# Second attention: the division by the softmax sums moved behind the product with the values

### What is the reference?

```python
def _attn(q, k, v):
    s = jnp.einsum('bhqd,bhkd->bhqk', q, k) * SCALE
    p = jax.nn.softmax(s, axis=-1)
    return jnp.einsum('bhqk,bhkd->bhqd', p, v)
...
q = _ln((x @ Wq + bq).reshape(b, s1, H, HD), qn_w, qn_b)      # H = 16 heads of HD = 32
...
ctx = _attn(qT, k.transpose(0, 2, 1, 3), v.transpose(0, 2, 1, 3))
ctx_dca = _attn(qT, k_dca.transpose(0, 2, 1, 3), v_dca.transpose(0, 2, 1, 3))
...
ctx = ctx + DCA_WEIGHT * ctx_dca
return ctx @ Wo + bo
```

### What does the change do?

The weights of the 240 columns are no longer divided. POOL computes the ratio of the two sums (sum of the 240 columns times the inverse of the sum of the 16) and multiplies only the 16 columns by it, so that one factor, the inverse of the 240 columns' sum, is left for the whole row. That factor is applied behind the product with the values, where the heads lie along the partitions and the queries along the columns. To bring the inverse sums into this layout, PE multiplies, for each of the 4 heads of a group and each half of the queries, a column of inverse sums spread over 32 columns with the identity, into the free half of the bank `avb` (8 matmuls per group). ACT copies this half to `inv_f`, DVE multiplies it with the product into `ot_f`, and POOL makes the high part (an addition of zeros) and the low part from `ot_f`; for the last group ACT and DVE do that.

```diff
--- before.py
+++ after.py
@@ -1789,6 +1789,7 @@
         ff_var, ff_rstd = sb("ff_var", [P, 2, 4]), sb("ff_rstd", [P, 2, 4])
         between = sb("between", [P, 40])
         pt = sb("pt", [P, 2, HG, 2, S])
+        inv_f, ot_f, ratio, zeros = sb("inv_f", [P, S]), sb("ot_f", [P, S]), sb("ratio", [P, 4, 4]), sb("zeros", [P, S])
         ff_raw = x2.rearrange("p b t d -> p (b t) d")
 
         sc = turned.rearrange("p (a b) s -> p a b s", a=2)
@@ -1809,6 +1810,7 @@
         s_ready, s_max, s_bias, d_done, d_summed, e_done, r_done, p_done = (
             sem("s_ready"), sem("s_max"), sem("s_bias"), sem("d_done"), sem("d_summed"), sem("e_done"), sem("r_done"), sem("p_done"))
         t_ready, pt_done, av_ready, ot_hid, ot_lod = sem("t_ready"), sem("pt_done"), sem("av_ready"), sem("ot_hid"), sem("ot_lod")
+        ratio_done, inv_done, ot_done, zeros_set = sem("ratio_done"), sem("inv_done"), sem("ot_done"), sem("zeros_set")
 
         ff_loaded, ff_x_loaded, ring_loaded = sem("ff_loaded"), [sem("ff_x_loaded0"), sem("ff_x_loaded1")], sem("ring_loaded")
         ff_hid, ff_lod, ff_stat, ff_root, ff_xn = sem("ff_hid"), sem("ff_lod"), sem("ff_stat"), sem("ff_root"), sem("ff_xn")
@@ -1997,7 +1999,7 @@
 
             def last_out(i, bb, use, groups):
                 out, t = last_room[use][:], int(use[1]) * P
-                pe.wait_ge(ot_lod, GROUPS * (B - 1) + groups[-1] + 2)
+                pe.wait_ge(ot_lod, GROUPS * (B - 1) + groups[-1] + 1)
                 if groups[0] == 0:
                     pe.wait_ge(taken["o1"], B - 1)
                     pe.wait_ge(taken["qk"], GROUPS * B)
@@ -2021,7 +2023,7 @@
                     last = half == 1
                 elif use[0] == "o":
                     if half == 0:
-                        pe.wait_ge(ot_lod, GROUPS * (b + 1) + 1)
+                        pe.wait_ge(ot_lod, GROUPS * (b + 1))
                     for g in range(half * GROUPS // 2, (half + 1) * GROUPS // 2):
                         mm = three(out, ot_hi[:, bb % 2, g, t:t + P], ot_lo[:, bb % 2, g, t:t + P], wo_hi[:, g], wo_lo[:, g], g == 0, g == GROUPS - 1)
                     last = half == 1
@@ -2069,7 +2071,8 @@
 
             def turn_p(i, n, j):
                 head = 2 * (LOOP * i + n) + j
-                pe.wait_ge(p_done, head + 1)
+                if j == 0:
+                    pe.wait_ge(p_done, LOOP * i + n + 1)
                 pe.wait_ge(pt_done, head + 1)
                 out = ptb[:].rearrange("p (k s) -> p k s", k=2)
                 for k in range(2):
@@ -2081,14 +2084,19 @@
                 group = 2 * GROUPS * i + g
                 bb, at = divmod(g, GROUPS)
                 pe.wait_ge(pt_done, HG * group + HG + 1)
-                pe.wait_ge(ot_lod, group + 1)
+                pe.wait_ge(ot_done, group + 1)
                 if at == 0:
                     pe.wait_ge(taken["v0"], 2 * i + bb + 1)
                     pe.wait_ge(taken["v1"], 2 * i + bb + 1)
                 for k in range(2):
                     for j in range(HG):
                         h = at * HG + j
-                        mm = nc.tensor.matmul(avb[j * HD:(j + 1) * HD, 0:S], v[:, bb % 2, k, h * HD:(h + 1) * HD], pt[:, g % 2, j, k], start=k == 0, stop=k == 1)
+                        nc.tensor.matmul(avb[j * HD:(j + 1) * HD, 0:S], v[:, bb % 2, k, h * HD:(h + 1) * HD], pt[:, g % 2, j, k], start=k == 0, stop=k == 1)
+                first = 2 * (g % 2)
+                for t in range(2):
+                    for j in range(HG):
+                        at = 2 * (j % 2) + t
+                        mm = nc.tensor.matmul(avb[j * HD:(j + 1) * HD, S + t * P:S + (t + 1) * P], rinv[:, first + j // 2, 1, at:at + 1].to_broadcast([P, HD]), ident[:], start=True, stop=True)
                 mm.then_inc(av_ready, 1)
 
             def project_dca(m):
@@ -2216,7 +2224,7 @@
                     if pair(i, u - 4):
                         g = (u - 4) // 2
                         act.wait_ge(av_ready, 2 * GROUPS * i + g + 1)
-                        nc.scalar.copy(ot_hi[:, g // GROUPS % 2, g % GROUPS], avb[:, 0:S]).then_inc(ot_hid, 1)
+                        nc.scalar.copy(inv_f[:], avb[:, S:]).then_inc(inv_done, 1)
                     if pair(i, u):
                         exps(i, u, 1)
                 else:
@@ -2232,6 +2240,9 @@
                         act.wait_ge(ready[use], 2 * i + bb + 1)
                         nc.scalar.copy(xt_hi[:, 2 * j:2 * j + 2], room(use)[:].rearrange("p (c s) -> p c s", c=2)).then_inc(xt_hid, 1)
                 past = LOOP * i + u - (B * PAIRS - 1)
+                if past == 3:
+                    act.wait_ge(ot_done, GROUPS * B + 1)
+                    nc.scalar.copy(ot_hi[:, (B - 1) % 2, GROUPS - 1], ot_f[:]).then_inc(ot_hid, 1)
                 if past in (-5, -4):
                     split_ahead(past + 5)
                 if past in (0, 1):
@@ -2248,6 +2259,14 @@
         def _(pool):
             T = nc.gpsimd.tensor_tensor
             nc.gpsimd.memset(power[:], -0.5).then_inc(power_set, 1)
+
+            def split_out(i, g):
+                N = 2 * GROUPS * i + g
+                hi, lo = (w[:, g // GROUPS % 2, g % GROUPS] for w in (ot_hi, ot_lo))
+                pool.wait_ge(ot_done, N + 2)
+                T(hi, ot_f[:], zeros[:], ALU.add).then_inc(ot_hid, 1)
+                pool.wait_ge(ot_hid, N + 1)
+                T(lo, ot_f[:], hi.bitcast(F32), ALU.subtract).then_inc(ot_lod, 1)
 
             def gather(i, bb, n):
                 b = 2 * i + bb
@@ -2266,15 +2285,20 @@
             def step(i, u):
                 for bb, n in due(i, u, "gather"):
                     gather(i, bb, n)
+                if u == FIRST:
+                    nc.gpsimd.memset(zeros[:], 0.0).then_inc(zeros_set, 1)
                 if u == -2:
                     pool.wait_ge(bias_done, 1)
+                    pool.wait_ge(zeros_set, 1)
+                if u % 2 and pair(i, u - 5) and pair(i, u - 3):
+                    split_out(i, (u - 5) // 2)
                 if pair(i, u - 1):
                     n = u - 1
                     pool.wait_ge(r_done, LOOP * i + n + 1)
-                    p, r = prob[:, n % 4], rinv[:, n % 4]
-                    T(p[:, :, :, 0:DCA], p[:, :, :, 0:DCA], r[:, 0].rearrange("p (h t) -> p h t", h=2).unsqueeze(3).to_broadcast([P, 2, 2, DCA]), ALU.mult)
-                    for j in range(2):
-                        T(p[:, j, :, DCA:], p[:, j, :, DCA:], r[:, 1, 2 * j:2 * j + 2].unsqueeze(2).to_broadcast([P, 2, S - DCA]), ALU.mult).then_inc(p_done, 1)
+                    p, r = prob[:, n % 4], ratio[:, n % 4]
+                    T(r, rsum[:, n % 4, 1], rinv[:, n % 4, 0], ALU.mult).then_inc(ratio_done, 1)
+                    pool.wait_ge(ratio_done, LOOP * i + n + 1)
+                    T(p[:, :, :, 0:DCA], p[:, :, :, 0:DCA], r.rearrange("p (h t) -> p h t", h=2).unsqueeze(3).to_broadcast([P, 2, 2, DCA]), ALU.mult).then_inc(p_done, 1)
                 for bb, in due(i, u, "root"):
                     b = 2 * i + bb
                     pool.wait_ge(stat_done, 2 * b + 2)
@@ -2316,7 +2340,7 @@
             V.memset(credit[:, 1:2], 0.0).then_inc(x_kept[1], 32)
             V.memset(credit[:, 2:3], 0.0).then_inc(e_done, 2)
             V.memset(credit[:, 3:4], 0.0).then_inc(pt_done, 1)
-            V.memset(credit[:, 4:5], 0.0).then_inc(ot_lod, 1)
+            V.memset(credit[:, 4:5], 0.0).then_inc(ot_done, 1)
             V.memset(hsum[:], 0.0).then_inc(hsum_done, 1)
 
             def center_keys(rows, n):
@@ -2501,6 +2525,8 @@
                 if pair(i, u - 1):
                     dve.wait_ge(e_done, LOOP * i + n + 3)
                     dve.wait_ge(d_summed, LOOP * i + n + 1)
+                    if pair(i, n - 4):
+                        dve.wait_ge(av_ready, 2 * GROUPS * i + (n - 4) // 2 + 1)
                     V.reciprocal(rinv[:, n % 4], rsum[:, n % 4]).then_inc(r_done, 1)
                 for bb, in due(i, u, "stats"):
                     aggregate(i, bb)
@@ -2534,11 +2560,16 @@
                                     nmax[:, n % 2, 0].unsqueeze(2).to_broadcast([P, 4, DCA]), ALU.add).then_inc(s_bias, 1)
                 if u % 2 == 0 and pair(i, u - 4):
                     g = (u - 4) // 2
-                    dve.wait_ge(ot_hid, 2 * GROUPS * i + g + 1)
-                    low(ot_lo[:, g // GROUPS % 2, g % GROUPS], avb[:, 0:S], ot_hi[:, g // GROUPS % 2, g % GROUPS]).then_inc(ot_lod, 1)
+                    if pair(i, u - 6):
+                        dve.wait_ge(ot_lod, 2 * GROUPS * i + g)
+                    dve.wait_ge(inv_done, 2 * GROUPS * i + g + 1)
+                    V.tensor_tensor(ot_f[:], avb[:, 0:S], inv_f[:], ALU.mult).then_inc(ot_done, 1)
                 if u in (-7, -3):
                     take_dca((u + 7) // 4)
                 past = LOOP * i + u - (B * PAIRS - 1)
+                if past == 3:
+                    dve.wait_ge(ot_hid, GROUPS * B)
```

(1 more changed line is left out.)

### What does the profiler show before the change?

One profiled execution on the slowest core, in us unless ns is written; L12 is line 12 of the kernel. 1 busy time (PEld: TensorE's weight loads), 2 busy tenths in 40 slices (PEclk: granted clock), 3 DMA queues, 4 the chain that ended last, 5 costly groups with the idle time before them and its releaser, 6 DMA issues. The chain is left out here.

```text
span 3544.4 us, 66282 instructions
## 1 busy us (share of the span) xinstructions
PE 3464.4 (98%) x22490; PEld 3000.9 (85%) x22490; DVE 2313.4 (65%) x5703; ACT 1866.7 (53%) x4822; POOL 1339.6 (38%) x1345
## 2 busy tenths in 40 slices
PE   9999999999999999899999998899999989999999
PEld 8999999999999999799999996667777668888887
DVE  6666666656666666576767778787777754545543
ACT  5555555554444444455555554787777743333332
POOL 3222222332333322254544554777777640202020
PEclk9999999999999999899999999999999999999999
DMA  4566666535666665577767764222222245344341
GB/s 166 188 237 236 236 238 237 167 98 189 236 236 233 230 235 167 184 272 251 261 250 261 259 247 143 68 89 67 64 70 64 73 128 160 110 129 126 112 131 48
DMA packets 430862, 611.00 MB, mean 172 GB/s; under 512 B 95120, under 2 KB 226320, under 8 KB 426512
## 3 DMA queue, kind: packets, MB, share of 16 engines
q1 hardware_dynamic: 330128, 394.91, 34.1%
q10 hardware_dynamic: 90208, 179.32, 13.7%
q0 software_dynamic: 10272, 33.63, 2.8%
HBM read 339.34 MB, written 268.44 MB: 171 GB/s over the span
## 5 line engine op out<-in xcount | busy, mean ns | idle before, releaser
L853 POOL TENSOR_TENSOR a_prob<-a_prob,a_rinv 128x512 f32<-128x512 f32 x256 | 266.4, 1041 | 1005.2 <-DVE a_rinv L1071 1005.2
L773 ACT ACTIVATE a_prob<-a_prob,a_low_bias 128x256 f32<-128x256 f32 x512 | 256.5, 502 | 469.7 <-DVE a_low_bias L1062 468.2
L527 PE MATMUL a_pj<-a_xt,in_hi 128*128 128x256 f32 x1024 | 309.8, 302 | 0.1
L1378 POOL TENSOR_TENSOR e_act_hi<-e_act_f,e_zeros 128x256 fp32r<-128x256 f32 x128 | 181.5, 1418 | 308.0 <-DVE e_act_f L1608 308.0
L1392 PE MATMUL e_gb<-e_xt_hi,in_hi 128*128 128x256 f32 x1024 | 291.7, 285 | 1.4 <-DVE e_xt_lo L1587 1.4
L1393 PE MATMUL e_gb<-e_xt_lo,in_hi 128*128 128x256 f32 x1024 | 290.9, 284 | 0.0
L1394 PE MATMUL e_gb<-e_xt_hi,in_lo 128*128 128x256 f32 x1024 | 290.9, 284 | 0.0
L2997 DVE TENSOR_TENSOR raw_in<-turned,raw_in 128x512 f32<-128x512 f32 x224 | 151.9, 690 | 212.5 <-PE turned L2710 209.6
L529 PE MATMUL a_pj<-a_xt,in_lo 128*128 128x256 f32 x1024 | 289.0, 282 | 0.0
L528 PE MATMUL a_pj<-a_xt,in_hi 128*128 128x256 f32 x1024 | 288.8, 282 | 0.0
L901 DVE TENSOR_TENSOR a_ot_lo<-a_avb,a_ot_hi 128x256 fp32r<-128x256 f32 x256 | 108.4, 423 | 258.2 <-ACT a_ot_hi L782 258.0
(11 more groups left out here) (478 smaller groups left out, 11299.3 us busy)
## 6 DMA issues: line engine op xcount, KB each, us to landing
raw_in<-in_w_gate SPq DMA_DIRECT2D x39, 2048.0 KB, 8.2
x_sorted<-a_spare ACTq DMA_DIRECT2D x42, 1792.0 KB
y_sorted<-a_spare ACTq DMA_DIRECT2D x42, 1792.0 KB
raw_out<-in_w_out SPq DMA_DIRECT2D x40, 1024.0 KB
in_hi<-w_ops SPq DMA_DIRECT2D x224, 128.0 KB, 2.3
in_lo<-w_ops SPq DMA_DIRECT2D x224, 128.0 KB, 2.4
raw_in<-in_x SPq DMA_DIRECT2D x32, 512.0 KB, 6.1
xt_rows<-a_xt SPq DMA_DIRECT2D x16, 1024.0 KB, 5.9
```

The source lines that it names most:

```text
L527: nc.tensor.matmul(out, a_hi, b_hi, start=start, stop=False)
L773: e = nc.scalar.activation(prob[:, u % 4, t], prob[:, u % 4, t], ACT.Exp, bias=low_bias[:, u % 2, t:t + 1], scale=-1.0, accum_out=rsum[:, ...
L853: nc.gpsimd.tensor_tensor(prob[:, u % 4], prob[:, u % 4], rinv[:, u % 2].unsqueeze(2).to_broadcast([P, 2, S]), ALU.mult).then_inc(p_done, 1)
```

### How fast was the old version?

| what | us |
|---|---|
| time, median of 3 runs | 3545.21 (3540.28 to 3546.71) |
| the profiled execution | 3546.12, span 3544.4 |
| busy over the span: PE / DVE / ACT / POOL | 3464.4 / 2313.4 / 1866.7 / 1339.6 |
| POOL, multiplication of 128x480 weights by the inverse sums (L2277), 256 times | 254.8, 1.015 each |
| ACT, copy of turned weights to `pt` (L2192), 256 times | 153.7, 0.600 each |
| ACT, exponentials of 128x240 (L2182), 512 times | 232.2, 0.475 each |

### Faster or slower?

Run time went up by 0.65%.

| what | before | after |
|---|---|---|
| time, median of 4 runs each, us | 3544.78 (3540.28 to 3546.71) | 3565.73 (3564.87 to 3568.2) |
| the profiled execution, span | 3544.4 | 3566.4 |

The kernel became slower by 21 us: ratio 1.0065, 95% interval 1.0052 to 1.0077.

The account below looks back on a forecast made before the run. The prediction took PE, full from 2430 to 2800 us, to bound the second attention. Adding 24 us of products, taking back 16 us of waits and adding 1.5 us at the end gave about +9 us: 3554 us, 8 in 10 between 3537 and 3570.

Parts of the forecast that it names:

- step on the returned waits: Second attention: of 24 us of PE's waits for POOL's product and ACT's copy, 16 us come back, POOL's share largely, ACT's partly.
- PE sets the pace, and nothing is taken off it: Second attention, 2430 to 2800 us: PE busy 366.88 of 370 us; the change relieves POOL and only adds matmuls to PE.
- The eight products cost PE 24 us: Per group of the second attention: eight added matmuls cost 0.25 to 0.5 us, taken as 0.37; 64 groups add 24 us.
- The sentence that priced them: Sixteen products with the values hold PE for 1.00 us, 62 ns each; half the columns gives 31 to 62 ns.
- The 1.00 us that the forecast started from: PE's time for the products with the values, from 2524.02 us to the next matmul at 2525.02 us.
- The last group's longer chain, +1.5 us: End of the second attention: a multiplication and a copy ahead of the last projection add about 1.5 us.

### Why the prediction's range held and its step on the returned waits failed

The forecast was 3554 us, the sum of +24 us for the new products, -16 us of PE's waits and +1.5 us at the end. The measured 3565.73 us lies 4 us below the upper end of its range, 3537 to 3570 us, so the range held narrowly, with one of its three terms missing.

**PE sets the pace, and nothing is taken off it: right.** This was forecast from PE's 366.88 busy us of 370 in the stretch from 2430 to 2800 us. After the change the same stretch has 366.65 us of PE at full clock while POOL went from 269.39 to 197.40 us. The 41 intervals between the groups in the part where PE is full took 423.24 us before and 440.22 us after. With the eight products per group left out and all else of the change kept, they took 422.72 us. A POOL that is lighter by a quarter is worth nothing there.

**The eight products cost PE 24 us: near, partly by luck.** The forecast took 0.37 us per group, 46 ns for each of eight. Measured were 0.44 us in the timeline (1.44 us from the first product with the values to the next projection, 1.00 us before) and 0.41 us per interval where PE is full. Where PE rests it was less: 0.27 us in each of the intervals with ready-made keys and values, and nothing in the first and last five. **This is the main cause: with nothing but these products (and the wait that guards what they read) added to the kernel before, the time rose from 3542.93 to 3564.31 us, ratio 1.0062 (1.0045 to 1.0078), the whole loss of the change, whose own ratio was 1.0065 (1.0052 to 1.0077).** The sentence that priced them counted sixteen instructions as sixteen matmuls: the source has eight products with the values, and the trace shows two instructions for each. With the new ones counted alike, sixteen of them add 0.44 us, 27.5 ns each. That is about half of what the sixteen of double the width cost before another product of the same form, 0.89 us from 2538.68 to 2539.57 us in the kernel after, 56 ns each. The 1.00 us that the forecast started from, read up to a projection of another form, holds some 0.1 us that doesn't depend on the width. So twice the number was right, and a little over half the price: that the two slips nearly cancelled was luck.

The trace also shows that the four heads' products run side by side: 27.5 ns each, while four products with the identity on the full width, also of 128 columns, take 0.43 us from 2529.71 to 2530.14 us in the kernel before, 108 ns each:

```profile
2529.71 0.60 PE L2077 MATMUL d_ptb<-ident,raw_in 128*128 128x128 f32 x4
2530.14 0.38 PE L2055 MATMUL d_pj<-ident,raw_in 128*128 128x128 f32 x2
```

The Trainium skill, "TensorEngine Tiling (Array Packing)", section "Tiling Modes", says that different tiles can do their weight loads and matmuls in parallel; the trace agrees, with 27.5 against 108 ns.

**16 us of PE's waits come back: this step failed.** It took 16 us off the 24 us that PE waited for POOL's product and ACT's copy of the turned weights. In the kernel after these waits still are 22.4 us (16.1 and 6.3), all of them for ACT: 1.6 us went. In time, all of the change but the products is worth 9.4 us alone (3533.51 against 3542.93 us, ratio 0.9975, 0.9966 to 0.9985), of which some 3 to 5 us stand between executions of equal mean granted clock (at 0.992, 3536.86 against 3539.66 to 3541.55 us). In the full change none of it is left: the kernel after takes 3565.73 us, the kernel before with the products alone 3564.31 us. Three things went otherwise than forecast:

- In the stretch where the waits were counted, they did not go but changed hands. Before, PE waited 13.3 us there for ACT's copy of turned weights and 5.8 us for POOL. Without the products, with POOL light, it waited 16.2 us for ACT and not at all for POOL, and the 12 intervals took 118.88 against 119.40 us. POOL had only come last of several, a case that the forecast didn't weigh.
- What relief there was lay at the two ends, where PE is not full, and part of it is the clock's. In the last five intervals 49.62 us became 43.86 us, and 42.37 us without the products; with POOL dividing and the products there, it stayed at 48.86 us. In the first five, 55.50 us became 52.49 and 54.25 us in two executions of the kernel after. In the kernel before, part of the last stretch ran at the lower of PE's two clocks, 1.2 GHz, which it did not in the kernel after. These two rows give the granted clock as the share in the third column from the end, the first of the kernel before, the second of the kernel after:

```profile
2800.00:2864.00 64.00, 55.93 (x372) 36.68 (x368) 37.03 (x94) 44.68 (x143) 33.36 (x43) 0.84 0.09 34
```

```profile
2800.00:2885.00 85.00, 76.17 (x681) 55.08 (x680) 54.11 (x137) 63.14 (x208) 32.41 (x60) 1.00 0.11 38
```

- ACT waits longer in a bad place. At every second step it stands still until the product with the values is done, copies half of that bank, and only then does half of the exponentials and the copy that frees PE's bank for turned weights. That wait is in the kernel before as well; now the new products stand ahead of its end. Once per batch, in the stretch with ready-made keys, PE rests 2.1 us on it, where it had rests of 0.48 and 1.01 us before. The products alone, in the kernel before, make only 1.28 us of it. The other 0.8 us are a late start of ACT's copy, 0.84 us behind the end of the products and not 0.07, and it is seen where POOL, which has its divisions no longer, issues a gather of rows as the products end; why this should hold the copy up is open. With that half of the exponentials moved ahead of ACT's wait, and no other change, the rest became 1.23 us and the time 3556.19 us, 9.5 us less. That is about the size of what was missing between the two parts measured singly (+21.4 - 9.4 = +12.0) and the whole (+21), which by itself doesn't prove that it is the same.

How these 9.5 us are made up is settled in part. Two profiled executions, of that kernel and the second one of the kernel after, lie 9.7 us apart: 1.3 us before the first group, where the two kernels do the same work, 2.4 us in the first five intervals, 4.3 us in the next twelve, 0.3 us where PE is full, 0.8 us in the last five and 0.7 us behind them. The falls of the clock to 1.2 GHz add to it by chance: in one execution of the kernel after, all three pauses of 2.1 us were followed by the lower clock and intervals of 12.6 us; in another the same pauses were followed by 9.94, 9.94 and 11.03 us. The Trainium skill, "TensorE: Matmul & The Clock Gate", Part 1, says of a kernel's start that how many matmuls run at the lower clock varies between runs of the same kernel; these two executions show the like in the middle of one. How much of the start-up's and the last intervals' relief is POOL's lighter work and how much the place where the clock fell is left open.

**The last group's longer chain, +1.5 us: right in kind.** PE's wait ahead of the last projection grew from 1.0 to 1.9 us, and the time from the start of the last group's product to the end of the span from 682.25 to 683.79 us.

The sum as it stands: +17.0 us where PE is full, +13.6 us in the twelve intervals of ready-made keys (3.3 us for the products as measured alone, the rest ACT's pause and the lower clock behind it; in the second execution of the kernel after, where the clock mostly held, +6.7 us), +1.5 us at the end, -5.8 us in the last intervals, -4.4 us at the start (1.35 of them before the first group): 22 us in the profiled executions, 21 us in the medians, where +9 us was forecast. The price was near; the income was hardly there.

### What carries over to other kernels?

Work that is taken off an engine with rests is worth only what the pacing engine stops waiting, and a wait that names that engine may pass to the next one in line: look which engine would come last if this one were instant. Work that is put on the pacing engine costs its full price in every stage where that engine is full, however small; 0.41 us, 41 times, is 17 us. Where an engine waits for the pacing one, put the work that doesn't depend on that wait ahead of it. And before work is taken off an engine, look what it will start sooner: here it was a gather, which then stood beside a late copy.

### What did the runs show of the hardware?

- A matmul of fp32 operands in the source stands as two instructions in the trace (16 for 8), so a count in the trace is not a count in the source.
- Sixteen such instructions with 32 weight columns and 128 moving columns, in four column groups of PE, took 0.55 us up to a projection of another form behind them; sixteen with 256 moving columns took 1.00 us up to such a projection and 0.89 us up to those of 128. So the time goes about with the columns, plus some 0.1 us before the matmul of another form.
- ACT's copy of the inverse sums started 0.06 to 0.08 us behind the end that the profile models for the products in most groups, but 0.81 to 0.87 us behind it in 11 of 64, always the same ones, and 0.62 us in one more. In three profiled executions (two of the kernel after, and one of the same kernel with six idle matmuls put into each of these pauses of PE) these 34 late copies are exactly those where a gather of rows on POOL (`DMA_INDIRECT`, 1.0 us) had begun before the products ended and ended after them; the copy began 0.33 to 0.42 us behind the gather's end. In the kernel before with the products alone no gather lay there, and all 64 copies started within 0.07 us. The cause is open all the same: without the products, gathers lay over the end of the products with the values too, and the copies stood only 0.21 to 0.25 us behind it.
- The same rest of 2.1 us of PE was followed by the half clock in one execution and by the full clock in another.
